# Attention scores of layers 2 and 3 as four 64 by 64 tiles for two steps at a time

## The edit

Two consecutive score steps are made together. The eight heads of a chunk are split: the first four use contraction rows 0 to 63, the other four rows 64 to 127, and each of the two sequences fills 64 output partitions, so a pair of steps is four 64 by 64 tiles. The key block now repeats the keys of four heads where it repeated those of eight, which halves it; in layer 2 all four blocks are written before the attention begins, two instructions for each pair of sequences. The mask rows exist twice, at partitions 0 and 64. In layer 2 one pair covers both chunks, with 256 columns each, and the order of value products follows. In layer 3 the scores take turns in four banks (0, 1, 5, 6). TensorE does the scores of a pair at the even step and none at the odd one. The bookkeeping of PSUM banks (not shown) is adapted, since banks 5 and 6 are now used by both streams.

```diff
-SRING, TRING, OBANK = [0, 1], [2, 3], 4
+SRING, TRING, OBANK = {1: [0, 1], 2: [0, 1], 3: [0, 1, 5, 6]}, [2, 3], 4
...
-FIXED = {"y_bonus": VRING[0], "x_half1": SRING[0], "x_half2": SRING[0], "x_half3": SRING[0]}
+FIXED = {"y_bonus": VRING[0], "x_half1": 0, "x_half2": 0, "x_half3": 0, "y_turn2": ATTBANK}
...
+    if for_tensor and layer != 1:
+        if s % 2 == 1:
+            events = [event for event in events if event[0] != "S"]
+        elif layer == 2:
+            events.sort(key=lambda event: "T S PV O BACK".split().index(event[0]))
...
-        for kind, n in attention_part(layer, part):
+        ring = SRING[layer]
+        for kind, n in attention_part(layer, part, for_tensor=True):
             if kind == "S":
-                take("S", layer, n, bank=SRING[n % len(SRING)])
+                for k in range(n, n + (1 if layer == 1 else 2)):
+                    take("S", layer, k, bank=ring[k % len(ring)])
             elif kind == "T":
                 take("T", layer, n, bank=TRING[n % len(TRING)])
...
-    "kblk1": NB, "kblk2": NP * C * 2, "kblk3": 2 * NP * C - 2, "kblk3_dve": 2,
+    "kblk1": NB, "kblk2": NP * C, "kblk3": NP * C, "kblk3_dve": 2,
...
-        kblk = [arena[:, at + k * 2 * CH * LK3:at + (k + 1) * 2 * CH * LK3].rearrange("p (b n) -> p b n", b=2)
-                for k in range(2)]
+        kblk = [arena[:, at + k * 2 * BANK:at + (k + 1) * 2 * BANK] for k in range(2)]
...
+        def block_keys(layer, p, c, of_pair):
+            if layer == 2:
+                block = kblk[p][:, c * BANK:(c + 1) * BANK]
+            else:
+                block = kblk[c][:, :]
+            return block.rearrange("p (b h n) -> p b h n", b=2, h=CH // 2)[:, of_pair[0]:of_pair[-1] + 1]
...
+            step(pool.tensor_tensor(head4[:], head16[:, 0:CH // 2], head16[:, CH // 2:CH], ALU.add))
+            band(half_rows[0:2].rearrange("k (h l) -> k h l", l=L), [[1, 2], [0, L]], 1)
+            step(pool.tensor_copy(half_rows[L:L + 2], half_rows[0:2]))
...
-                for b2 in of_pair:
-                    src = keys(c, n_keys)[:, (2 * p + b2) * n_keys:(2 * p + b2 + 1) * n_keys]
-                    dst = kblk[n % 2][:, b2, 0:CH * n_keys].rearrange("p (h n) -> p h n", h=CH)
-                    pool.tensor_tensor(dst, src[:, None, :].to_broadcast([P, CH, n_keys]),
-                                       head16[:, :, None].to_broadcast([P, CH, n_keys]), ALU.mult)\
-                        .then_inc(sig[f"kblk{layer}"], 1)
+                first, n_seqs = 2 * p + of_pair[0], len(of_pair)
+                src = keys(c, n_keys)[:, first * n_keys:(first + n_seqs) * n_keys].rearrange("p (b n) -> p b n", b=n_seqs)
+                shape = [P, n_seqs, CH // 2, n_keys]
+                pool.tensor_tensor(block_keys(layer, p, c, of_pair), src[:, :, None, :].to_broadcast(shape),
+                                   head4[:, None, :, None].to_broadcast(shape), ALU.mult)\
+                    .then_inc(sig[f"kblk{layer}"], 1)
...
-                for n in range(2):
+                for n in range(NP * C):
                     key_block(2, n, L)
-
-            def x_att2(j, part):
-                for kind, n in attention_part(2, part):
-                    if kind == "S" and n + 2 < NP * C:
-                        pool.wait_ge(*full(j, "S", 2, n))
-                        key_block(2, n + 2, L)
...
-            def pair_scores(layer, n_keys, mask, heads):
-                def score(j, dst, n):
-                    per_chunk = CH // heads
-                    p, c, part, slot = n // (C * per_chunk), n // per_chunk % C, n % per_chunk, n // per_chunk
-                    if part == 0:
-                        if layer == 3 and slot < 2:
-                            pe.wait_ge(sig["kblk3"], nth(j, "kblk3", slot + 1))
-                            pe.wait_ge(sig["kblk3_dve"], nth(j, "kblk3_dve", slot + 1))
-                        else:
-                            pe.wait_ge(sig[f"kblk{layer}"], nth(j, f"kblk{layer}", 2 * slot + 2 - 2 * (layer == 3)))
-                    halves = [dst[b2 * L:(b2 + 1) * L, :] for b2 in range(2)]
-                    pe.matmul(dst[:], half_rows[:], mask[:, p, None, :].to_broadcast([2, heads, n_keys]),
-                              start=True, stop=False)
-                    for b2 in range(2):
-                        at = (2 * p + b2) * L
-                        ins = pe.matmul(halves[b2], qT[:, c, at:at + L], kblk[slot % 2][:, b2, part * BANK:(part + 1) * BANK],
-                                        start=False, stop=True)
-                    return ins
+            def pair_scores(layer, n_keys, mask):
+
+                def score(j, n):
+                    p = n // 2 if layer == 2 else n // 2 // C
+                    chunks = list(range(C)) if layer == 2 else [n // 2 % C]
+                    if layer == 3 and n // 2 < 2:
+                        pe.wait_ge(sig["kblk3_dve"], nth(j, "kblk3_dve", n // 2 + 1))
+                    pe.wait_ge(sig[f"kblk{layer}"], nth(j, f"kblk{layer}", C * p + chunks[-1] + 1))
+                    for r in range(2):
+                        pe.wait_ge(*spare(j, "S", layer, n + r))
+                    rows_of = [slice(r * L, (r + 1) * L) for r in range(2)]
+                    for r in range(2):
+                        two = slice(r * L, r * L + 2)
+                        pe.matmul(bank("S", layer, n + r)[:], half_rows[two],
+                                  mask[two, p, None, :].to_broadcast([2, BANK // n_keys, n_keys]), start=True, stop=False)
+                    width = BANK // len(chunks)
+                    for k, c in enumerate(chunks):
+                        for b2 in range(2):
+                            at = (2 * p + b2) * L
+                            for r in range(2):
+                                block = block_keys(layer, p, c, [b2])[rows_of[r], 0].rearrange("p h n -> p (h n)")
+                                ins = pe.matmul(bank("S", layer, n + r)[b2 * L:(b2 + 1) * L, k * width:(k + 1) * width],
+                                                qT[rows_of[r], c, at:at + L], block, start=False,
+                                                stop=c == chunks[-1])
+                                if b2 == 1 and c == chunks[-1]:
+                                    ins.then_inc(fills("S", layer, n + r), 1)
                 return score
...
-                p, c = n // C, n % C
-                w = 2 * (HD + 1)
+                p, w = n // 2, 2 * (HD + 1)
                 for m in range(BANK // P):
-                    k = BANK // P * c + m
+                    k = m // 2 * (CH // 2) + n % 2 * 2 + m % 2
...
-                dve.tensor_scalar(mask2[:], mask2_raw[:], 1.0, -MASKED, ALU.subtract, ALU.mult)
-                dve.tensor_scalar(mask3[:, :, 0:L], mask3_raw[:], 0.0, MASKED,
-                                  ALU.is_equal, ALU.mult).then_inc(sig["mask_rows"], 1)
+                for r in range(2):
+                    two = slice(r * L, r * L + 2)
+                    dve.tensor_scalar(mask2[two], mask2_raw[:], 1.0, -MASKED, ALU.subtract, ALU.mult)
+                    ins = dve.tensor_scalar(mask3[two, :, 0:L], mask3_raw[:], 0.0, MASKED, ALU.is_equal, ALU.mult)
+                ins.then_inc(sig["mask_rows"], 1)
...
-                    dve.tensor_tensor(kblk[n][:, 1, 0:CH * LK3].rearrange("p (h n) -> p h n", h=CH),
-                                      src[:, None, :].to_broadcast([P, CH, LK3]),
-                                      head16[:, :, None].to_broadcast([P, CH, LK3]), ALU.mult)\
+                    shape = [P, CH // 2, LK3]
+                    dve.tensor_tensor(block_keys(3, 0, n, [1])[:, 0], src[:, None, :].to_broadcast(shape),
+                                      head4[:, :, None].to_broadcast(shape), ALU.mult)\
                         .then_inc(sig["kblk3_dve"], 1)
...
```

More of the change, by code:

```diff
@@ L66 @@
 NORMS = {"x": 4, "y": 2}
-CONSTS_BUILT = 55
-FIXED = {"y_bonus": VRING[0], "x_half1": SRING[0], "x_half2": SRING[0], "x_half3": SRING[0]}
+CONSTS_BUILT = 57
+FIXED = {"y_bonus": VRING[0], "x_half1": 0, "x_half2": 0, "x_half3": 0, "y_turn2": ATTBANK}
 def steps_of(layer, first, last):
@@ L90, with attention_part @@
 ]
-def attention_part(layer, s, for_scalar=False):
+def attention_part(layer, s, for_scalar=False, for_tensor=False):
     n, per, events = STEPS[layer], PER_O[layer], []
@@ L113, in psum_plan @@
     place, uses, turn = {}, [0] * 8, {"x": 0, "y": 0}
+    own, stream = {"x": [0] * 8, "y": [0] * 8}, ["x"]
     def take(*name, bank=None, ring=None):
@@ L120, in take @@
         assert name not in place
-        place[name] = (bank, uses[bank])
+        place[name] = (bank, uses[bank], stream[0], own[stream[0]][bank])
         uses[bank] += 1
+        own[stream[0]][bank] += 1
     def attention(layer, part):
         per = PER_O[layer]
-        for kind, n in attention_part(layer, part):
+        ring = SRING[layer]
+        for kind, n in attention_part(layer, part, for_tensor=True):
             if kind == "S":
```

(58 more changed lines are left out.)

## The computation

```python
# layer 2
scores = jnp.einsum('bhqd,bhkd->bhqk', q, k) * scale
scores = jnp.where(mask, scores, mask_value)
attn = jax.nn.softmax(scores, axis=-1)
out = jnp.einsum('bhqk,bhkd->bhqd', attn, v)
# layer 3, keys of x and latents together
attn = jnp.einsum('bkhd,bnhd->bhkn', q, kmat) / DH
attn = jnp.where(full_mask[:, None, None, :], attn, -jnp.inf)
attn = jax.nn.softmax(attn.astype(jnp.float32), axis=-1).astype(q.dtype)
attn_out = jnp.einsum('bhkn,bnhd->bkhd', attn, v).reshape(b, k_len, H)
```

## Where the time went without the edit

| | before |
|---|---|
| time, median of 3 runs | 2710.86 us (2709.64 to 2719.11) |
| profiled execution, own time | 2709.05 us |
| its span in the trace | 2707.3 us |
| TensorE busy | 2334.9 us (86%) |
| VectorE busy | 1343.0 us (50%) |
| ScalarE busy | 1193.9 us (44%) |
| GpSimd busy | 832.1 us (31%) |
| key blocks on GpSimd (224 instructions) | 351.1 us |
| key matmuls of the scores of layers 2 and 3 | 207.1 us |
| chain that ended last | TensorE 49%, issue 25%, VectorE 17%, ScalarE 5%, GpSimd 4% |

### One profiled run, no edit

How to read it: one execution, slowest core, us unless ns; L and a number is a source line. 1 busy time by engine, 2 the same in 40 slices (tenths; PEclk the granted TensorE clock), 3 DMA queues, 4 the chain that set the end, 5 groups by cost and what they waited for, 6 DMA issues and landing times.

```text
span 2707.3 us, 44369 instructions
## 1 busy us (share of the span) xinstructions
PE 2334.9 (86%) x15364; PEld 1548.1 (57%) x15364; DVE 1343.0 (50%) x2579; ACT 1193.9 (44%) x2492; POOL 832.1 (31%) x651
## 2 busy tenths in 40 slices
PE   4688988888888898988899888888988899888878
PEld 3356555565566555655565556555655565556645
DVE  2464454546545464454546545464454645545443
ACT  2344434445444444444445444444444444444343
POOL 3242241323313342242323313332142422423222
PEclk8699999999999999999999999999999999999999
DMA  6000000000000000000000000000000000000000
GB/s 171 13 5 5 17 5 17 1 10 12 5 17 5 12 6 5 17 5 15 3 5 17 5 17 1 13 9 5 17 5 13 5 5 17 5 17 1 5 1 5
DMA packets 82574, 34.76 MB, mean 13 GB/s; under 512 B 61892, under 2 KB 81640, under 8 KB 82408
## 3 DMA queue, kind: packets, MB, share of 16 engines
q1 hardware_dynamic: 80676, 30.85, 4.5%
q10 hardware_dynamic: 1732, 1.27, 0.2%
HBM read 27.91 MB, written 4.19 MB: 12 GB/s over the span
## 4 chain that ended last, share of the span: by engine, by line
PE 49%; issue 25%; DVE 17%; ACT 5%; POOL 4%; DVEq 0%; POOLq 0%; ACTq 0%
PE bank L1032 19%; PE bank L1374 5%; DVE mx L1636 4%; PE bank L1295 3%; PE bank L1085 3%; PE bank L1184 3%; PE bank L1257 3%; DVE probs L1640 3%; DVE scan L1575 2%; PE bank L1407 2%; PE bank L1317 2%; DVE scan L1568 2%; PE bank L1054 2%; POOL b_tok L660 1%; DVE sx L1515 1%
## 5 line engine op out<-in xcount | busy, mean ns | idle before, releaser
L700 POOL TENSOR_TENSOR arena<-arena,head 128x512 f32<-128x512 f32 (+1 forms) x224 | 351.1, 1593 | 673.5 <-ACT arena L775 380.7
L898 ACT ACTIVATE probs<-probs 128x512 f32<-128x512 f32 x320 | 201.4, 629 | 371.4 <-DVE probs L1640 371.1
L1636 DVE TENSOR_REDUCE mx<-bank 128x8 f32<-128x512 f32 (+1 forms) x320 | 219.2, 685 | 139.4 <-PE bank L1257 84.5
L1184 PEld LDWEIGHTS bank<-ident,probs 128*128 128x128 f32 x1280 | 146.2, 144 | 234.9 <-issue 114.2
L775 ACT ACTIVATE probsT<-bank 128x512 f32<-128x512 f32 x320 | 188.5, 589 | 182.7 <-PE bank L1184 181.5
L1184 PE MATMUL bank<-ident,probs 128*128 128x128 f32 x1280 | 211.3, 289 | 50.1 <-ACT probs L898 26.1
L1640 DVE TENSOR_TENSOR probs<-bank,mx 128x512 f32<-128x512 f32 x320 | 221.1, 691 | 19.1
L1627 DVE TENSOR_TENSOR b_tok<-bank,b_tok 128x512 f32<-128x512 f32 x64 | 44.2, 691 | 374.8 <-PE bank L1374 279.2
L675 POOL TENSOR_TENSOR scan<-scan,rT 128x512 f32<-128x512 f32 x128 | 188.8, 1494 | 120.5 <-DVE scan L1575 120.5
L1295 PE MATMUL bank<-arena,qT 128*64 128x512 f32 x768 | 207.1, 618 | 0.0
L754 ACT ACT_TABLE_LOAD x131 | 168.1, 1283 | 14.6 <-issue 12.3
(11 more groups left out here) (232 smaller groups left out, 4374.1 us busy)
## 6 DMA issues: line engine op xcount, KB each, us to landing
Kaug<-in_mask_Bx1xSxS_ff SPq DMA_DIRECT2D x64, 128.0 KB, 2.7
x_tok<-in_x SPq DMA_DIRECT2D x16, 256.0 KB, 2.7
ctx_tok<-in_ctx SPq DMA_DIRECT2D x16, 256.0 KB, 2.7
out<-b_tok SPq DMA_DIRECT2D x16, 256.0 KB, 2.2
m_w<-in_L_xattn_mlp_w SPq DMA_DIRECT2D x2, 1024.0 KB
fc_w<-in_L_xattn_fc_w SPq DMA_DIRECT2D x1, 1024.0 KB
proj_w<-in_L_xattn_proj_w SPq DMA_DIRECT2D x1, 1024.0 KB
crow<-in_ctx SPq DMA_DIRECT2D x32, 4.0 KB
```

The source lines that it names most:

```text
L700: pool.tensor_tensor(dst, src[:, None, :].to_broadcast([P, CH, n_keys]), head16[:, :, None].to_broadcast([P, CH, n_keys]), ALU.mult)\
L898: act.activation(slot, slot, ACT.Exp).then_inc(sig[f"exp{layer}"], 1)
L1184: ins = pe.transpose(bank("T", layer, n)[:, m * P:(m + 1) * P], probs[n % 3][:, m * P:(m + 1) * P], ident[:])
L1636: dve.tensor_reduce(top, scores, AX, ALU.max).then_inc(sig["vector_step_x"], own_x.one())
```

## Forecast, written ahead of the run

TensorE was taken as busiest, sharing the pace with VectorE where the change acts. Layer 3 terms of 2.3 us in each of 16 groups, 37 us, less a few for two more mask preparations, gave 2674 us (2635 to 2704, 8 of 10).

## Measured

Slower: a run takes 0.68% more time than it did.

The changed kernel takes 2729.01 us (median of 10 runs, 2712.12 to 2737.60) against 2710.25 us for the kernel before: ratio 1.0068, 95% interval 1.0043 to 1.0092. It is slower by 18.8 us. The profiled execution took 2712.12 us, the shortest of the ten and the one with the highest granted clock (0.927, the others 0.918 to 0.924), so the trace shows less of the loss than the median has.

The account below looks back on a forecast made before the run.

Parts of the forecast that it names:

- 2.3 were forecast: Layer 3, path: 1.0 us subtraction, about 0.3 us ready scores, about 1.0 us at the end; 2.3 us per group.
- In layer 2 ... I expect nearly nothing there: Layer 2 scores: nearly no gain expected, since VectorE is occupied there by the scans of the other stream.
- The rival that was named as the strongest: Float32 score tiles run one after another: 2 us more for each of four layer 3 pairs, about 2800 us; slower-by-over-0.5% chance 0.07.
- about 1.2 us for its keys: TensorE key matmuls: a pair of steps needs about 1.2 us instead of 2.1, mostly where TensorE would then wait.
- 1.0 us in each group for the subtraction `sx`: Layer 3 VectorE: halved GpSimd block work no longer runs beside the subtraction, 1.72 us against 0.69 in layer 0; saves 1.0 us.
- 0.3 us for scores that lie ready in four banks: Layer 3: scores ready in four banks remove small VectorE waits, about 0.3 us per group, an estimate.
- "About 1.0 us" at the end of layer 3: End of layer 3: TensorE ahead, so transpose back not late and next one spared its 0.81 us wait; about 1.0 us.

## Afterwards

### Why the prediction was wrong

The forecast was 2674 us; 2729.01 was measured. The main cause is GpSimd in layer 2: without the key blocks that it wrote there it starts its next job, the product of the scan with `rT`, some 5.5 us earlier in the stage, beside both `x_v` instructions on VectorE (layer 0's product of `rT` and `kT`), which grow from 27.8 to 42.3 us in all; TensorE waits behind them. With this product alone made to wait until VectorE is past `x_v`, the changed kernel took 2694.01 us, 0.9931 of the kernel before (0.9914 to 0.9948), instead of 1.0068, and the layer 2 stage of its profile (from the first V product to the last output product) took 34.04 us in a group instead of 35.70. In layer 3, besides, the TensorE time that was saved became waiting, the granted clock fell, and the stage gained 0.41 us in a group where 2.3 were forecast.

- "In layer 2 ... I expect nearly nothing there": this step failed. It asked whether the shorter scores would help VectorE there, and not what GpSimd would do with the time it was given. TensorE waits there for VectorE, 3.00 us where it was 0.74, and `x_v` takes 14.5 us more, beside a loss of 18.8. How much of the one is in the other is an estimate: the layer 2 stage of the profiles grew by 0.50 us in a group (35.20 to 35.70), 8 us in 16.
- The rival that was named as the strongest, four tiles of scores that go one after another, did not come: a pair of steps was expected to take about 1.2 us for its keys, and took 1.09. That saving was mostly off the path, as foreseen.
- 1.0 us in each group for the subtraction `sx`, which runs on VectorE during layer 3, freed of GpSimd's key blocks: right on its instruction, 37.4 to 22.0 us in 16 groups. It did not reach the end: the layer 3 stage (from the last V product to the last output product) went from 27.99 to 27.58 us only.
- 0.3 us for scores that lie ready in four banks, so that VectorE waits less: not won. Ahead of the row maxima of the layer 3 stage, the first one left out, VectorE was idle for 0.74 us in a group before and 0.92 after (worked out from the starts and ends of its instructions), as the last pair ran at the lower clock and came late.
- "About 1.0 us" at the end of layer 3, with TensorE ahead, so that a transpose would no longer wait 0.81 us for VectorE: failed. TensorE was ahead, so it waited (2.14 us in nearly every group), its granted clock fell below 1.00 and the last pair took 1.98 us. The transpose waited 0.81 us as before, and it did so too where useless matmuls kept the clock at 1.00: it waits for VectorE's scaling of the output (`o_tok`), and TensorE's being ahead did not bring that forward. With GpSimd held in both places, the stage took 27.75 us on average; with useless matmuls in two of its waits as well, it took 26.5 us in 14 of 15 groups. Even that is only 1.5 us less than the 27.99 before the change.
- The forecast took for granted that GpSimd work which shrinks only takes pressure off VectorE. Three VectorE lines show the sum: 15.4 us won on `sx`, 14.5 lost on `x_v`, 15.9 lost on `x_w` (layer 0's mix that reads `sx`, which met GpSimd's residual additions at the end of layer 3). The last did not show in the time: with the residual additions alone held back the kernel took 2727.77 us, as the change did.

One thing qualifies the comparison with the kernel before: there `x_v` already collided in part (27.8 us, against 13.6 without a collision). So the 2694.01 us hold up to 14.2 us, an estimate from these two numbers, that are won from a collision of the old kernel and not from the change. The old kernel was not run with GpSimd held back there. Of the 17.9 us that the kernel with the wait is faster than the one before (2711.92 in the same runs), little is then left for the score tiles.

Left open: why the clock falls outside these stages. The layer 1 stage took 40 us in many groups and 41 to 48 in others, with a clock of 0.82 to 0.96, in the kernel before and in the experiments, but not in the profile of the changed kernel. This blurs the sum of a single profile: with the `rT` product held, the layer 1 stage of the profile took 41.92 us on average against 39.97, and this profile is only 13 us shorter where the medians differ by 35.

### What to carry to other kernels

When work is taken from an engine off the path, ask what it does next and what runs on its neighbours at that moment: here a GpSimd instruction that began some 5.5 us earlier in its stage cost more than the change gained, and one wait more took the kernel from 1.0068 to 0.9931 of the time before. A matmul stage whose pace another engine sets gains little by less TensorE work (27.99 to 27.58 us here), and the added waiting can lower the clock for the work that follows; read the granted clock of the stage before and after.

### What the runs showed of the hardware

- VectorE instructions with two inputs in SBUF were 2 to 3 times as long beside GpSimd: `x_v` 464 ns alone and 1360 beside, `sx` 0.69 and 1.72 us; GpSimd's own pair went from 2.32 to 3.34 us. The row maximum, which reads PSUM, kept its 0.68 to 0.69 us in both kernels, also beside GpSimd's key blocks. The Trainium skill, "SBUF — State Buffer", section "Who interferes with whom", has the rule: a VectorE instruction with two SBUF inputs contends with a GpSimd instruction that reads SBUF. These rows agree. In both kernels each slowed `x_v` ended 0.28 us after the GpSimd instruction that had begun ahead of it (17 before, 32 after); each slowed `sx` before ended 0.55 us after it.
- Four float32 tiles of 64 by 64 ran in 1.09 us, the time of two tiles of 128 by 64 (1.08). The Trainium skill, "TensorEngine Tiling (Array Packing)", section "Key Properties", says that tiles operate independently; the trace agrees.
- Less work lowered the granted clock: the layer 3 stage had 1.000 before and 0.900 after, and got 1.000 back in 14 of 15 groups with useless matmuls in its waits. The longest wait of TensorE inside the stage was 1.01 us before and 2.14 after in nearly every group, and the fall followed it. With the useless matmuls that wait was 0.84 us in the group read, and none in the stage was above 1.33 in any group; the fall did not come in this stage, but in 7 of 15 groups in the next. The Trainium skill, "TensorE: Matmul & The Clock Gate", section "HAM oscillation — how this bites in real kernels", tells of a clock that falls while TensorE waits for DMA; here the waits were for VectorE and ScalarE.
